# Two residual additions on GpSimd wait for later events, and the two interleaved programs are merged in a new order

## What was changed

In the first program on GpSimd, the addition of `bo0` waits in the middle parts for `x3_ready`, raised by the last normalisation pass of the part before, and no longer for `dve1`, whose last rise is that norm's aggregated statistics. The addition of `beta` waits for `hotT_ready`, raised after the routing, and no longer for `x1_ready`, raised by the last pass of the first norm. The strings in `ORDER` are replaced for VectorE, TensorE, ScalarE, GpSimd and the DMA queue; both strings of each key have the same number of pieces. The instructions themselves are the same. The diff, with three of the eleven changed strings:

```diff
--- before.py
+++ after.py
...
     ("both", "vector"):
-        "000110111010110110011110001011101111011110011111011011011111101101010110111100100001011101010011"
-        "110011110101000011101000011110100001010101010111100111111010111111111011111111101111111111111111"
-        "010111110111110101000010101110001011100100101001101000110110101000111001000010011101000011101010"
-        "001010110001010000110010010001111101110001101000000100000000000001000000001000100000000010000001"
-        "0010001000000111011000100000100100100011010100000010000100110101111110100101100000010100000010",
+        "001000101111101110011110110011010111011110011111101010111111010110110110011101100000111101100011"
+        "110101101100010110111000010010110000110011110011010111011110111111110111111111101111111111111111"
+        "110101111110101011001001100110001010111000101010110001001011010100111001000100101110010001011010"
+        "001110110000010011000010010001111101111010001000000100000001000000000000000001000000010001000000"
+        "1001000000110001001011000100010100101010100100000001001001011001111111010110010100000100000000",
...
     ("both", "tensor"):
-        "100111110111100101010101101101101110101101101010101101011010110110101110100101101001101010101011"
-        "101010111010111010111111101010111011101101111011010001111101001010101010100101100101101110010110"
-        "100010101001011010101100010110100111011001011111111111111111010111111111111111110111001111110011"
-        "111110111010011010011111011011000001000000000000000101010000000020000002000202002200222222",
+        "101001101111110011101001101101011101110101101101001101011010011110100111100110101101010100001111"
+        "010101111010110110111111101011011011101101111011010011011000101110101010010110101001101101010101"
+        "010010101001011010011010101110001010111001011111111111111111011011111111111111111101111001010111"
+        "111110101100111011001111010111000000010000000001000001010000000020200000000200202020222222",
...
     ("both", "gpsimd"):
-        "000110101110110001010111011001011001111111111111101010100110101010110010010110011010000010100",
+        "000110101110110001100111001110011010111111111111100110101010101001101011001010011010000011000",
...
@@ -1330,7 +1330,7 @@
             yield
             if both:
                 pool.wait_ge(s["x_next"], upto("x_next"))
-                pool.wait_ge(s["dve1"], upto("dve1"))
+                pool.wait_ge(s["x3_ready"], upto("x3_ready"))
             nc.gpsimd.tensor_tensor(xb[:, :, :], xr[:, :, :], row_t("bo0"), ALU.add).then_inc(s["xb_ready"], 1)
             if both:
                 yield from first_heads_pool(pool, first_a, 0, 0)
@@ -1339,7 +1339,7 @@
                 yield from first_heads_pool(pool, first_a, 0, 0)
             yield from rstd_step(pool, 1, 0)
             yield
-            pool.wait_ge(s["x1_ready"], upto("x1_ready", 1))
+            pool.wait_ge(s["hotT_ready"], upto("hotT_ready", 1))
             nc.gpsimd.tensor_tensor(xb[:, :, :], x1[:, :, :], row_t("beta"), ALU.add).then_inc(s["x1b_ready"], 1)
             yield from rstd_step(pool, 1, 1)
             yield from rstd_step(pool, 1, 2, 2)
```

More of the change, by code:

```diff
@@ L57 @@
     ("first", "vector"):
-        "000001011001010000010100010111001100011001110110000111010110101011010100001011110011111011001001"
-        "111010000101110101010100010111110101010000000000000000000000000000000000000000000000000000000000"
+        "000001011001010000010100010110011100011001110110000111010110101011010100001011110011111011001001"
+        "111010001111000000111111000001111100110000000000000000000000000000000000000000000000000000000000"
         "000000000000000000000000000000000000000000000000000000000",
@@ L67 @@
+        "110101101100010110111000010010110000110011110011010111011110111111110111111111101111111111111111"
+        "110101111110101011001001100110001010111000101010110001001011010100111001000100101110010001011010"
+        "001110110000010011000010010001111101111010001000000100000001000000000000000001000000010001000000"
+        "1001000000110001001011000100010100101010100100000001001001011001111111010110010100000100000000",
     ("last", "vector"):
-        "000000000010000111101001011110110001101001110110111111110111011101011010110000111011000010011010"
@@ L69 @@
-        "011000100111010001011011001001101100100111010010011011001001110100010111000101100011001010000000"
+        "000000000010000111100011011110110001100011110110111111110110111001111001101111000000111000011000"
+        "111001000111010001011011001001101100100111010010011011001001110100010111000011100011001100000000"
         "00000000000000000000000000000000000000000000",
     ("first", "tensor"):
-        "010001101000000011001011010110011010100111000101100110110101010110001011011010110110001110011010"
@@ L73 @@
-        "1101011001000220000000000000020000000000000000000000000000000000000000020002200222222",
+        "010001101000000011011110000110100000111110001101100110110101010110001011011010110110011100011011"
+        "0001110011000220000000000000020000000000000000000000000000000000000000020002200222222",
     ("both", "tensor"):
-        "100111110111100101010101101101101110101101101010101101011010110110101110100101101001101010101011"
-        "101010111010111010111111101010111011101101111011010001111101001010101010100101100101101110010110"
@@ L79 @@
+        "111110101100111011001111010111000000010000000001000001010000000020200000000200202020222222",
     ("last", "tensor"):
-        "000000100100011110101101001110010111011010111101011000110011110001010101001011010011001010101010"
-        "101100110101001100101010011100010101001100000000000000000000000000000000000000000000000000000000"
+        "000000011000011110011011001110010111011010111110011001000111110000110110001011010011001010101010"
+        "101100110101001100101001111000011100011000000000000000000000000000000000000000000000000000000000"
@@ L82 @@
         "000000000000000000",
     ("first", "scalar"):
-        "010100001001001100001110100111010001101001001110100110101011101110101001010101010100000000000000"
-        "00000000000000000000100000000000022202022222222",
+        "010100001010011000011100001111000011110000111100001111000111101111000011110001111000000000000000"
+        "00000000000000000000000000000000022220022222222",
     ("both", "scalar"):
-        "111010010110110011110101000111111101010111110010010110100011111110000111110000111010011111110111"
@@ L88 @@
-        "101011111011101111110111101101011011101000110110010110100011011001001110100111000101110100001101"
-        "010111100010011111011111111111110111110011011101000001101100000000000000000000000000000020220222"
+        "111010011010110101110101001101111100011111011100011100010111101110010011100101011001111110101111"
+        "101111101110111101110111110101010101111000101111000111000101110100010110100011100101110000110110"
+        "011100101010011111011111111111111011011101010111001000101100000000000000000000000000000022002222"
@@ L90 @@
         "222222",
     ("last", "scalar"):
-        "000000100010101110100111011001111110100011010110011100000111101001111000011100001111001001101000"
-        "11101010011100101001010000000000000000000000000000000000000",
+        "000001000011001101100111011001111110001100111111100000001111000011110000111100001111000011110000"
+        "11110000111100001111000000000000000000000000000000000000000",
     ("first", "gpsimd"):
@@ L100 @@
     ("both", "sync"):
-        "1111110111",
+        "1111111011",
 }
```

## What the kernel has to compute

```python
x = _layernorm(x + _L0_attn_ref(x, ...), axis=-1)      # 16 heads of 64, bias bo
x = _layernorm(x + _L0_ffn_ref(x, ...), axis=-1)       # routes each token to one of 64 tiles
x = _layernorm(x + _L1_attn_ref(x, ...), axis=-1)      # linear and windowed attention, gated
x = _layernorm(x + _L1_ffn_ref(x, ...), axis=-1)       # causal attention, then 8 experts, layernorm
```

```python
y = xf + ffn_out
y = (y - mu) / jnp.sqrt(var + EPS_LN) * norm_gamma + norm_beta
```

## Where the time went without the edit

| | |
|---|---|
| median of 3 runs | 2313.84 us (2310.08, 2313.84, 2326.81) |
| profiled execution, its own time | 2315.99 us |
| its span, granted TensorE clock | 2314.2 us, 0.984 |
| busy DVE / ACT / POOL | 1601.9 / 1344.2 / 849.3 us |
| chain that ended last | PE 74%, DVE 13%, POOL 5%, ACT 4%, issue 4% |

### Profiler output for the unedited kernel

One profiled execution on the slowest core, in us unless ns is written; L12 is line 12 of the kernel. 1 busy time (PEld: TensorE's weight loads), 2 busy tenths in 40 slices (PEclk: granted clock), 3 DMA queues, 4 the chain that ended last, 5 costly groups with the idle time before them and its releaser, 6 DMA issues.

```text
span 2314.2 us, 44705 instructions
## 1 busy us (share of the span) xinstructions
PE 2190.1 (95%) x16091; PEld 1532.7 (66%) x16091; DVE 1601.9 (69%) x5015; ACT 1344.2 (58%) x3784; POOL 849.3 (37%) x1010
## 2 busy tenths in 40 slices
PE   8999999999999999999999999999999999999897
PEld 6655666856668566776667666686666856667465
DVE  5666686686767867678775778758676686766752
ACT  5336574764657656576556657476564765646542
POOL 3313471055510644117521356114561064510630
PEclk9999999999999999999999999999999999998999
DMA  4000001000010000110001100001001010010101
GB/s 153 28 1 1 1 1 37 20 33 1 1 56 2 33 1 1 55 34 1 1 10 47 33 2 1 26 31 33 1 1 46 11 33 1 2 46 2 33 3 49
DMA packets 24726, 50.48 MB, mean 22 GB/s; under 512 B 3316, under 2 KB 3900, under 8 KB 24252
## 3 DMA queue, kind: packets, MB, share of 16 engines
q1 hardware_dynamic: 24508, 47.63, 6.3%
HBM read 45.52 MB, written 2.10 MB: 21 GB/s over the span
## 4 chain that ended last, share of the span: by engine, by line
PE 74%; DVE 13%; POOL 5%; ACT 4%; issue 4%; DMA 0%; SPq 0%; ACTq 0%; DVEq 0%; POOLq 0%
PE ps L1534 10%; PE ps L1511 10%; PE ps L651 5%; PE ps L668 5%; PE ps L1546 4%; PE ps L875 4%; PE ps L1460 4%; PE ps L602 4%; PE ps L913 4%; PE ps L1443 4%; PE ps L1415 3%; PE ps L1404 3%; PE ps L805 3%; PE ps L786 2%; PE ps L841 2%
## 5 line engine op out<-in xcount | busy, mean ns | idle before, releaser
L1058 POOL TENSOR_TENSOR rstd<-ve,half_neg 128x4 f32<-128x4 f32 (+1 forms) x56 | 66.9, 1194 | 909.9 <-DVE ve L1039 909.9
L1534 PEld LDWEIGHTS ps<-wbuf,QK 128*128 128x128 f32 x2048 | 263.9, 192 | 97.0 <-issue 95.3
L1325 POOL TENSOR_TENSOR E<-E,ri 128x512 f32<-128x512 f32 x240 | 249.2, 1041 | 147.4 <-DVE ri L1113 147.4
L1637 ACT ACTIVATE QK<-ps,cols 128x512 f32<-128x512 f32 x256 | 172.4, 686 | 196.9 <-PE ps L1511 196.6
L1511 PE MATMUL ps<-h2T,wbuf 128*128 128x512 f32 x512 | 271.1, 619 | 3.7 <-ACT QK L1637 3.7
L1766 POOL TENSOR_TENSOR work<-work,ri 128x128 f32<-128x128 f32 x480 | 231.2, 507 | 117.4 <-DVE ri L1686 116.6
L1534 PE MATMUL ps<-wbuf,QK 128*128 128x128 f32 x2048 | 271.6, 276 | 0.0
L936 ACT ACTIVATE E<-ps,nm 128x256 f32<-128x256 f32 x480 | 225.0, 482 | 73.8 <-DVE nm L1106 73.5
L1759 POOL TENSOR_TENSOR rn<-ss,half_neg 128x8 f32<-128x8 f32 x120 | 195.9, 1638 | 156.6 <-DVE ss L1662 153.5
L1597 ACT ACTIVATE work<-ps,nm 128x128 f32<-128x128 f32 x480 | 202.6, 444 | 64.0 <-DVE nm L1678 63.5
L1106 DVE TENSOR_REDUCE nm<-ps 128x2 f32<-128x512 f32 x256 | 169.8, 681 | 29.3 <-PE ps L651 28.1
(11 more groups left out here) (279 smaller groups left out, 4563.0 us busy)
## 6 DMA issues: line engine op xcount, KB each, us to landing
wbuf<-in_w SPq DMA_DIRECT2D x128, 256.0 KB, 3.2
xT<-in_xT SPq DMA_DIRECT2D x8, 256.0 KB, 3.4
xr<-in_xr SPq DMA_DIRECT2D x8, 256.0 KB, 3.9
bias_t<-in_bias_t SPq DMA_DIRECT2D x1, 2048.0 KB
out_y<-xn SPq DMA_DIRECT2D x8, 256.0 KB, 2.1
wqkv<-in_wqkv SPq DMA_DIRECT2D x1, 1536.0 KB
wo<-in_wo SPq DMA_DIRECT2D x2, 512.0 KB, 7.6
rows<-in_rows SPq DMA_DIRECT2D x1, 531.0 KB, 6.4
```

The source lines that it names most:

```text
L1325: nc.gpsimd.tensor_tensor(L.E[:, g % 4, :, :], L.E[:, g % 4, :, :], L.ri[:, g, :].unsqueeze(2).broadcast_to((P, NT, S)), ALU.mult)\
L1534: last = nc.tensor.matmul(bank2[2 + x % 2][:, t * P:(t + 1) * P], hid[:, x % 2, c, t * P:(t + 1) * P], w2[:, x % WB, c, :], start=(c == 0) ...
```

## Forecast, written ahead of the run

TensorE, busy 2190.1 us or 95% of the span, was taken to bound the kernel. Removing 7 x 2 x 0.94 = 13.2 us of collisions from 2313.84 gave 2300.6, predicted as 2301 us, range 2280 to 2322.

## Measured

About level: a run takes 0.46% less time than it did.

The changed kernel takes 2304.39 us (2300.77 to 2316.2, 12 runs) against 2315.01 us (2310.08 to 2327.12, 12 runs) for the kernel before: ratio 0.9954, 95% interval 0.9937 to 0.9971, that is 10.6 us faster. The profiled execution took 2306.97 us, with a span of 2305.2 us at a granted clock of 0.982 (before: 2314.2 us at 0.984).

What follows compares the result with a forecast made beforehand.

Steps and rivals of the forecast that it cites:

- fourteen collisions: Two GpSimd additions beside normalisation passes in each of seven middle parts: 7 x 2 x 0.94 = 13.2 us to be saved.
- Both collisions on the path: At the layer norms TensorE's transposes wait 1.23 and 1.81 us for the two groups, more than 0.94 each.
- The moved additions hold up nothing new: The beta and bo0 results in the middle parts are not needed soon, so nothing new should wait.
- The merge order: New interleaving of both programs on all engines, not costed from the rows: plus or minus 15 us around zero.
- The feared two more waits of 1.81 us in each part: Strongest way to end slower: new order adds TensorE waits, 7 x 2 x 1.81 = 25 us, giving about 2326 us.

## Looking back

### Why the prediction was right

The forecast was 2301 us, 13.2 us below before. Its sum was fourteen collisions: in seven middle parts two GpSimd additions each stretch a group of four normalisation passes by 0.94 us. Measured were 2304.39 us, 10.6 us below before (2315.01 us in the same comparison; the forecast counted from 2313.84). The main cause is the one that was forecast; the sum left out what takes some of it back.

- **Main cause, right.** A 1.26 us GpSimd addition that starts 0.06 to 0.07 us ahead of four normalisation passes makes them take 2.05 us and not 1.11. Moving the two additions behind the passes, with nothing else changed, gave a ratio of 0.9955 (0.9943 to 0.9966), the whole change 0.9954 (0.9937 to 0.9971). The Trainium skill, "SBUF — State Buffer", section "Who interferes with whom", says of VectorE in a 2-port mode and GpSimd: "Whoever issues first gets the shared pair for the whole instruction; the other **fully blocks** (not throttle)." No view here names the mode in which a pass runs. In its times the trace agrees for VectorE beside these additions: a held pass that started at 752.84 took 1.28 us and ended at 754.12, just behind the addition's end at 754.03, and with the addition in four pieces no pass was held past 0.497 us.
- **Both collisions on the path, right.** TensorE's transposes waited 26.3 us for the passes before and 13.6 us after: 12.7 us less, where 13.2 were forecast. All seven middle parts were alike: fourteen groups of 2.05 us before, none after.
- **The moved additions hold up nothing new, right.** Their results aren't needed soon. The beta addition ran where VectorE had nothing to do for 2.6 us, and the bo0 addition behind the last pass; no wait for either appeared.
- **The merge order, left at plus or minus 15 us around zero.** These 15 us were a guess, worked out from no row, and with them the range, 2280 to 2322, also held the time before; that the measured time lies in it says little. Alone the new order measured 1.0049 (1.0028 to 1.007) and, a second time, 1.001 (0.999 to 1.0031), and together with the waits it added nothing to what they give alone. In the trace it removed 5.0 us of TensorE waits (3.2 for GpSimd's scaling, 1.8 at L786) and put in 3.9 us of others, and TensorE's idle time with the old waits was 124.0 and 121.3 us against 124.1. It did make new collisions: a VectorE addition of 0.69 us (L1227) now runs in every middle part beside a GpSimd multiplication and takes 1.12 us, and the TensorE wait behind it (L765) grew from 0.9 to 2.2 us in total. In the profiled executions TensorE idled 111.3 us with the waits and the new order and 107.9 us with the waits alone, so the strings, if anything, take back a little. The feared two more waits of 1.81 us in each part did not come.
- **What the sum lacked: the clock.** It took every microsecond of wait as one of time. In the profiled executions TensorE idled 12.8 us less but was busy 3.8 us longer, at a mean granted clock of 0.982 and not 0.984. Its busy time follows that mean, whatever the kernel: 2186.0 us at 0.986 and 2210.9 us at 0.973 (both with the new order alone), 2190.1 us at 0.984 (before), 2193.9 us at 0.982 (after). The clock has two levels, 1.2 and 2.4 GHz, so a mean of 0.984 over 2314.2 us means some 74 us at the lower level, and 0.982 over 2305.2 us some 83 us. An estimate from the two executions of the new order alone (65 and 126 us at the lower level, 24.9 us apart in busy time) is 0.4 us of busy time for each such microsecond; 9 us more of them make the 3.8 us. Windows of two middle parts around the beta addition's old place show where some of them lie (us; busy us of PE, PEld, DVE, ACT, POOL; granted clock, DMA share, GB/s), before:

```profile
900.00:940.00 40.00, 37.31 (x226) 26.66 (x225) 27.09 (x97) 16.73 (x23) 3.25 (x3) 0.96 0.05 14
1177.00:1217.00 40.00, 36.14 (x226) 26.59 (x223) 27.62 (x100) 17.30 (x24) 3.25 (x3) 1.00 0.04 14
```

and after:

```profile
900.00:940.00 40.00, 38.24 (x211) 27.00 (x210) 25.58 (x97) 17.48 (x25) 3.28 (x3) 0.91 0.04 14
1177.00:1217.00 40.00, 38.24 (x211) 27.28 (x210) 25.73 (x98) 17.68 (x25) 3.29 (x3) 0.91 0.05 14
```

The mean clock is 0.91 in both after, where it was 0.96 and 1.00: some 7 us at the lower level, where it was 3 and none. (The windows stand at the same times, not at the same instructions, so the busy times in them don't compare the same work.) TensorE waits less around this place than before, 0.30 us and not 1.23 at the transposes; that this caused the lower clock was not tested.

- **How much of the missing 2.6 us this explains stays open.** In the runs at a clock of 0.986 or above the changed kernel took 2300.8 to 2302.0 us and the kernel before 2310.0 to 2313.4 us, so at an equal clock too they are some 10 us apart and not 13.2. With the waits alone the one run at 0.985 took 2298.3 us, 12.4 us less than the one of the kernel before at that clock (2310.7), and four more took 2301.6 to 2305.3 us at 0.982, where the kernel before mostly ran at 0.986. That fits a full saving that is in part paid back in clock, with the rest lost to the new order, but one run at one clock doesn't show it.

### What to carry to other kernels

Look for a group of equal VectorE instructions whose longest one is far above the median: a neighbour on GpSimd can be the reason, and the timeline shows it. If the GpSimd work isn't wanted soon, start it behind the whole group, not merely later, and put it where VectorE waits for something else; cutting it in four pieces here only shortened the hold, from 0.94 to 0.60 us. After a new merge order look again, as it can start other pairs together. Count the gain only where TensorE's own wait for that group is at least as long as the hold.

### What the runs showed of the hardware

- The hold is one-sided in time: GpSimd's addition took 1.26 us beside the passes and 1.27 us away from them, and four quarters took 1.69 us both beside passes and at the start of the kernel, where no pass ran. In these places VectorE paid.
- A VectorE addition of two SBUF tiles is held too: 1.12 us and not 0.69 when it starts 0.58 us before the end of a GpSimd multiplication.
- Not every GpSimd instruction holds the passes. Before the change the power of -0.5 on 128x8 elements ran beside four passes, which still took 1.11 us:

```profile
750.97 1.11 DVE L1049 TENSOR_SCALAR xn<-acc,mv,rstd 128x128 f32<-128x128 f32 x4
...
751.14 1.66 POOL L1058 TENSOR_TENSOR rstd<-ve,half_neg 128x8 f32<-128x8 f32 x1 [0.97 <-DVE ve L1039]
```

The hold "for the whole instruction" of the Trainium skill, "SBUF — State Buffer", section "Who interferes with whom", does not show for this one; spans on GpSimd are rough, so that the trace can't say how long it touched memory.
- The granted clock moved the time of one kernel more than this change did: 2312 us at 0.986 and 2334 us at 0.973 for the kernel with the new order alone.
